# A graph-attention layer with residual and layer norm: the value products of a group of graphs gathered in one block, the fourth output product and its layer norm moved into the next group's time

## The chip, the cores and the metric

The kernel runs on one core of a Trainium2 chip. The metric is the device time of one execution in microseconds (us); lower is better. The times of before are those of three runs, and one further execution was profiled.

## The reference

64 graphs of 128 nodes with 384 features. Attention has 12 heads of 32 features, the adjacency matrix is added to the logits as a bias, and the result is added to the input and layer-normalised:

```python
q = (x @ Wq.T).reshape(B, N, 12, 32)
k = (x @ Wk.T).reshape(B, N, 12, 32)
v = (x @ Wv.T + bv).reshape(B, N, 12, 32)
a = einsum('bnhd,bmhd->bhnm', q, k) * 384**-0.5 + adj[:, None]
a = where(all(a == 0, axis=-1)[..., None], -inf, a)   # rows of zeros give zero output
o = einsum('bhnm,bmhd->bnhd', nan_to_num(softmax(a)), v).reshape(B, N, 384)
y = x + o @ Wo.T + bo
out = (y - mean(y)) / sqrt(var(y) + 1e-5)             # over the 384 features
```

## The kernel before

**Tiling.** The 64 graphs are 16 groups of 4 (`GB = 4`). The 384 features are 3 chunks of 128, each of which holds 4 heads. A unit is one graph with one chunk, so a group has 12 units, and unit u is graph u % 4 of chunk u // 4. A body handles one group g in 3 steps, step s being chunk s. Bodies 0, 1, 15 and the end are written out; bodies 2 to 14 are one loop.

**Precision.** Each operand of a projection is split into a high and a low part, and a projection is three passes (high by high, low by high, high by low) of three matmuls each, nine in all. For queries and keys the third pass reads the low part of the transposed input, `xT_lo`.

**Engines.** TensorE (PE) computes everything that is a product. VectorE (DVE) takes the logits out of PSUM (`minus_logits`, L464), takes row maxima of absolute values (L472) and forms the factor of each row (`scale_of_rows`, L478 and L485); it adds the bias to v (L503), the residual to y (L523), makes the low part of the attention output (`low_oT`, L494), the high part of the next group's input (`round_xT`, L510), and the layer norm (L532 to L544). ScalarE (ACT) computes the exponentials (L337), copies queries and keys out of PSUM (L347), copies the transposed probabilities (L353) and rounds the attention output (`round_oT`, L360). GpSimd (POOL) scales the probabilities (`scale`, L265), makes `xT_lo` for the next group (`low_xT`, L270), negates adj (L239), adds bo to the rows of x (`add_bo`, L255) and raises the variance to the power -1/2 (L310). SyncE (SP) issues the DMAs in program order.

**Order on PE.** In step s of body g: value products of chunk s - 2 (those of the group before for s < 2), scores of chunk s, the first half of the projections (s = 0: `project_qk` 2 and 3; s = 1: v of graphs 0 to 2; s = 2: `project_out` of graphs 1 to 3 of the group before), the transposes of chunk s - 1, and the second half (s = 0: `project_qk` 4 and 5; s = 1: v of graph 3 and output of graph 0; s = 2: `project_qk` 0 and 1 of the next group). Every engine executes its own list in order, and semaphores tie the lists together.

**Order on POOL and DVE near the change.** In step 1 DVE ends with `round_xT` (three casts) and then `scale_of_rows` of unit 7. POOL scales unit 7 and only then, at the start of step 2, makes the three pieces of `xT_lo`:

```python
if nxt and cur and s == 2:
    for kc in range(NC):
        low_xT(g + 1, kc)
for j in range(GB):
    if cur:
        scale(g, GB * s + j)
```

The third pass of `project_qk(g + 1, 0)` waits for the last of them:

```python
if i == 0 and n == 2:
    pe.wait_ge(xT_lo_done, at(g, NC, NC - 1))
```

**PSUM.** Of the 8 banks four hold scores and transposes (`ps_scores`), one the value products (`ps_oT`), and three (`ps_proj`) the projections, by the tables `QK_BANK`, `V_BANK` and `OUT_BANK`.

Of the kernel before, what the change touches and what calls it, by code (L numbers as in the profile page):

```python
# [14 lines left out]
GB = 4  # L15


def graph_attention(nc, x, xT, adj, wqT, wkT, wvT, woT, bv, bo, out):
# [10 lines left out]
    A_RING, E_RING, PT_RING = 4, 12, 4  # L29
# [4 lines left out]
    with ctx:  # L34
# [56 lines left out]
        V_BANK = (1, 2, 0, 1)  # L91
        OUT_BANK = (2, 0, 1, 2)
# [75 lines left out]
        def _(sp):  # L168
# [32 lines left out]
            def body(g, prev2, prev, cur, nxt):  # L201
                if cur and nxt:
                    sp.wait_ge(xT_hi_done, at(g, NC, NC - 1))
                    sp.wait_ge(xT_lo_done, at(g, NC, NC - 1))
                    load_xT(g + 1)
                    sp.wait_ge(neg_adj_done, at(g, GB, GB - 1))
                    load_adj(g + 1)
                if cur and not nxt:
                    sp.dma_start(x_last[:], x[g * GB:(g + 1) * GB].rearrange("b n d -> n b d")).then_inc(x_last_loaded, 16)
                if prev2:  # L210
                    store(g - 2)
                if cur and nxt:
                    if prev:
                        sp.wait_ge(y_done, at(g - 1, GB, GB - 1))
                    load_x(g)
                if prev and not cur:
                    for b in range(GB):
                        sp.wait_ge(normed, at(g - 1, GB, b))
                        sp.dma_start(out[(g - 1) * GB + b], y_last[:, b]).then_inc(stored, 16)

            def first_group():
                body(0, prev2=False, prev=False, cur=True, nxt=True)

# [4 lines left out]
        def _(pool):  # L228
# [49 lines left out]

            def first_group():
# [41 lines left out]
        def _(act):  # L321
# [27 lines left out]
            def copy_probs_T(g, u):  # L349
                act.wait_ge(transposed, at(g, UNITS, u))  # L350
                if u % GB == 0 and not (known(g, 0) and u == 0):
                    act.wait_ge(values_done, at(g, STEPS, u // GB - 1))
# [3 lines left out]
            def round_oT(g, c, first):  # L356
# [3 lines left out]
                nc.scalar.copy(oT_hi[:, oT_slot(g, c)], ps_oT[:]).then_inc(oT_hi_done, 1)  # L360
# [41 lines left out]
            def body(g, prev2, prev, cur, nxt):  # L402
                for s in range(STEPS):
                    w = chunk_of(g, s - 2, prev, cur)
                    if w and s < 2:
                        round_oT(*w, first=False)
# [7 lines left out]
                    if w and s == 2:  # L414
                        round_oT(*w, first=False)
# [3 lines left out]
                    if cur:  # L419
                        exp_unit(g, GB * s + 2, prev)  # L420
                        if s == 0:
                            copy_qk(g, 4)
                        if s == 2 and nxt:
                            copy_qk(g + 1, 0)
# [9 lines left out]
        def _(dve):  # L434
# [57 lines left out]
            def low_oT(g, c):  # L492
                dve.wait_ge(oT_hi_done, at(g, STEPS, c))
                nc.vector.tensor_tensor(oT_lo[:, oT_slot(g, c)], ps_oT[:], oT_hi[:, oT_slot(g, c)].bitcast(F32), ALU.subtract) \  # L494
# [17 lines left out]
            def first_probs_T(u):  # L512
                dve.wait_ge(transposed, at(0, UNITS, u))
                dve.wait_ge(values_done, at(0, STEPS, u // GB - 1))
# [19 lines left out]
            def mean_and_variance(g, b):  # L534
                dve.wait_ge(w_lo_done["q"], 2)
                dve.wait_ge(stats_done, at(g, GB, b))
# [118 lines left out]
            def body(g, prev2, prev, cur, nxt):  # L655
# [3 lines left out]
                for s in range(STEPS):  # L659
# [3 lines left out]
                    w = chunk_of(g, s - 2, prev, cur)  # L663
                    if w and s < 2:
                        low_oT(*w)
                    if cur:
                        logits_waits(g, s)
                    if cur and s < 2:
                        masked_inverse(*((g, GB - 1) if s else (g - 1, UNITS - 1)))
                    if prev and cur and s == 2:  # L670
                        residual(g - 1, 0, ps_proj[OUT_BANK[0]])
                    if cur:
                        for j in range(GB):
                            minus_logits(g, GB * s + j)
                    if cur and s == 1:
                        v_copy(g, 0)
                        v_copy(g, 1)
                    if prev and cur and s == 2:
                        residual(g - 1, 1, ps_proj[OUT_BANK[1]])
                        residual(g - 1, 2, ps_proj[OUT_BANK[2]])  # L680
                    if cur:
                        absolute_max(g, GB * s)
                        scale_of_rows(g, GB * s)
                    if cur and s == 1:
                        v_copy(g, 2)
                    if prev and cur and s == 2:
                        residual(g - 1, 3, ps_proj[OUT_BANK[3]])
                    if cur:
                        absolute_max(g, GB * s + 1)
                        scale_of_rows(g, GB * s + 1)  # L690
                    if w and s == 2:
                        low_oT(*w)
                    if prev and cur and s == 2:
                        for b in range(GB):
                            statistics(g - 1, b, y)
                    if prev2 and s == 0:
# [3 lines left out]
                    if cur:  # L700
                        absolute_max(g, GB * s + 2)
                        absolute_max(g, GB * s + 3)
                    if prev and cur and s == 2:
                        for b in range(GB):
                            mean_and_variance(g - 1, b)
                        var_plus_eps(g - 1, 0, GB, var_eps_done)
                    if cur and s == 1:
                        v_copy(g, 3)
                    if cur:
                        scale_of_rows(g, GB * s + 2)  # L710
                    if nxt and cur and s == 1:
                        for kc in range(NC):
                            round_xT(g + 1, kc)
                    if cur and (s == 0 or s == 2):
                        inverse_of_sums(g, GB * s + 3)
                    if cur and nxt and s == 1:
# [4 lines left out]
        def _(pe):  # L721
# [73 lines left out]
            def values(g, c, very_first):  # L795
# [3 lines left out]
                if not very_first:  # L799
                    pe.wait_ge(oT_lo_done, at(g, STEPS, c - 1))  # L800
                for b in range(GB):
                    for h in range(HC):
                        ch = (c * HC + h) * HD
                        last = pe.matmul(ps_oT[h * HD:(h + 1) * HD, b * N:(b + 1) * N], v[:, b, ch:ch + HD],  # L804
                                         probs_T[:, b, h], start=True, stop=True)
                last.then_inc(values_done, 1)

            def first_half(g, s, outs=(1, 2, 3)):
# [6 lines left out]
                if s == 1:  # L815
                    for b in range(3):
                        pe.wait_ge(qk_copied, at(g, 2 * NC, 3 + b))
                        project_v(g, b)
                if s == 2:
                    for b in outs:  # L820
                        pe.wait_ge(*((v_done, at(g, GB, b + 1)) if b < 3 else (y_done, at(g - 1, GB, 0))))
# [3 lines left out]
                        project_out(g - 1, b, ps_proj[OUT_BANK[b]])  # L825

            def second_half(g, s, nxt):
                if s == 0:
                    pe.wait_ge(qk_copied, at(g, 2 * NC, 2))
                    project_qk(g, 4)  # L830
                    pe.wait_ge(qk_copied, at(g, 2 * NC, 3))
                    project_qk(g, 5)
                if s == 1:
                    pe.wait_ge(v_done, at(g, GB, 0))
                    project_v(g, 3)
                    if nxt:
                        pe.wait_ge(v_done, at(g, GB, 1))
# [3 lines left out]
                if s == 2 and nxt:  # L841
                    for i in range(2):
                        pe.wait_ge(y_done, at(g - 1, GB, 1 + i))
                        project_qk(g + 1, i)

            def last_out(g, c, graphs):

                pe.wait_ge(oT_lo_done, at(g, STEPS, c))
                for b in graphs:
                    if c == 0:  # L850
                        pe.wait_ge(y_done, at(g - 1, GB, b + 1))
                    project_out(g, b, ps_proj[b], (c,))

            def first_group():
# [22 lines left out]
                for b in range(3):  # L877
                    pe.wait_ge(qk_copied, 4 + b)
# [4 lines left out]
                pe.wait_ge(v_done, 1)  # L883
# [3 lines left out]
                pe.wait_ge(probs_T_done, GB)  # L887
# [3 lines left out]
                for i in range(2):  # L891
                    pe.wait_ge(v_done, 3 + i)
# [6 lines left out]
            def body(g, prev2, prev, cur, nxt):  # L899
# [10 lines left out]
                for s in range(STEPS):  # L910
                    if not nxt and s == 2:
                        scores(g, 2, prev)
                        values(g, 0, very_first=False)
                        first_half(g, 2, outs=(0, 1))
                        pe.wait_ge(logits_done, at(g, UNITS, UNITS - 1))
                        transposes(g, 1)
                        first_half(g, 2, outs=(2,))
                        values(g, 1, very_first=False)
                        first_half(g, 2, outs=(3,))
# [4 lines left out]
                    first_half(g, s)  # L924
# [3 lines left out]
                    second_half(g, s, nxt)  # L928
# [32 lines left out]
```

## Time and profile before

| | |
|---|---|
| median of three runs | 621.28 us (620.84 to 622.83) |
| profiled execution: time, span of its instructions | 623.06 us, 621.0 us |
| busy in the span | PE 607.3 us (98%), DVE 557.7 (90%), ACT 474.5 (76%), POOL 371.4 (60%) |
| mean DMA traffic | 72 GB/s |
| mean granted TensorE clock | 0.993 of 2.4 GHz |

The span runs from the first to the last instruction of the core. A busy share counts what an engine had in execution; weight loads of PE (PEld) overlap its matmuls and are listed apart. A bracket behind a timeline row gives idle time of the engine just before, and what released it.

### The profile page before, as it was taken

The page shows a single profiled execution, that of the slowest core. Times are in us where ns is not written, and L with a number is a line of the kernel's source. Part 1 is how long each engine was busy: PE and PEld are TensorE (multiplying, and loading weights), DVE is VectorE, ACT ScalarE, POOL GpSimd, SP SyncE. Part 2 cuts the span into 40 slices and gives each one's busy share as a digit, 9 for nine tenths or more (in the row PEclk, how much of TensorE's full clock was granted, in tenths as well). Part 3 has the DMA queues.
Part 4 walks back from the last instruction along what each step waited for, and adds up shares of the span by engine and source line. Part 5 has one row for each costly group of instructions (what it writes and reads, how often), then busy time and mean ns, then how long its engine had stood idle before and what let it go on. Part 6 is the DMA issues. An engine that isn't in the chain of part 4 may idle for free.

```text
span 621.0 us, 19057 instructions
## 1 busy us (share of the span) xinstructions
PE 607.3 (98%) x5870; PEld 533.6 (86%) x5870; DVE 557.7 (90%) x2553; ACT 474.5 (76%) x1878; POOL 371.4 (60%) x392
## 2 busy tenths in 40 slices
PE   8998999999999999999999999999999999999995
PEld 6877989889798898988889898898989889898894
DVE  5976999999989998999999989998999999989996
ACT  2987788687868877688787867878688777877891
POOL 1675574666747566574665747566574665837751
PEclk8998999999999999999999999999999999999999
DMA  8220031310313113031310313113031310313102
GB/s 263 102 70 2 2 120 53 119 51 0 118 51 118 51 45 124 0 118 51 118 51 0 118 51 118 51 30 130 9 118 51 106 63 0 118 51 103 52 2 102
DMA packets 30695, 44.99 MB, mean 72 GB/s; under 512 B 1232, under 2 KB 28368, under 8 KB 30672
## 3 DMA queue, kind: packets, MB, share of 16 engines
q1 hardware_dynamic: 30672, 44.70, 21.0%
q8 instruction: 12, 0.20, 0.1%
q14 instruction: 11, 0.09, 0.0%
HBM read 32.11 MB, written 12.58 MB: 72 GB/s over the span
## 4 chain that ended last, share of the span: by engine, by line
PE 95%; DVE 2%; ACT 1%; DMA 1%; issue 1%; SPq 0%; POOLq 0%; POOL 0%; DVEq 0%; ACTq 0%
PE ps_proj L747 31%; PE ps_proj L757 17%; PE ps_proj L767 17%; PE ps_scores L792 14%; PE ps_scores L783 8%; PE ps_oT L804 7%; DVE neg_logits L464 1%; ACT probs L337 1%; DMA xT_raw<-in_xT 1%; PE ps_proj L727 0%; PE ps_proj L731 0%; PE ps_proj L729 0%; ACT xT_hi L367 0%; DVE row_scale L485 0%; ACT q_sb L347 0%
## 5 line engine op out<-in xcount | busy, mean ns | idle before, releaser
L337 ACT ACTIVATE probs<-neg_logits,neg_max 128x128 f32<-128x128 f32 x768 | 300.1, 403 | 97.7 <-DVE neg_max L464 97.5
L265 POOL TENSOR_TENSOR probs<-probs,row_scale 128x512 f32<-128x512 f32 x192 | 203.7, 1064 | 220.5 <-DVE row_scale L485 219.8
L464 DVE CUSTOM_DVE_ANT_0 neg_logits<-ps_scores,neg_adj 128x128 f32<-128x128 f32 x768 | 165.9, 286 | 2.8 <-PE ps_scores L783 2.8
L337 ACT ACTIVATION_READ_ACCUMULATOR probs<-neg_logits,neg_max 128x1 f32 x768 | 153.3, 200 | 0.0
L472 DVE TENSOR_REDUCE abs_max<-neg_logits 128x4 f32<-128x512 f32 x192 | 126.1, 676 | 0.0
L353 ACT COPY probs_T<-ps_scores 128x512 f32<-128x512 f32 x190 | 97.3, 601 | 15.7 <-PE ps_scores L792 15.6
L792 PE MATMUL ps_scores<-ident,probs 128*128 128x128 f32 x768 | 92.4, 274 | 3.1 <-DVE neg_max L464 3.1
L792 PEld LDWEIGHTS ps_scores<-ident,probs 128*128 128x128 f32 x768 | 86.9, 141 | 7.2 <-DVE neg_max L464 4.0
L767 PE MATMUL ps_proj<-wo_hi,oT_hi 128*128 128x384 f32 x189 | 65.9, 349 | 0.0
L767 PE MATMUL ps_proj<-wo_hi,oT_lo 128*128 128x384 f32 x189 | 64.0, 338 | 0.0
L464 DVE DVE_READ_ACCUMULATOR2_ANT neg_max<- 128x1 f32 x768 | 63.9, 83 | 0.0
L767 PE MATMUL ps_proj<-wo_lo,oT_hi 128*128 128x384 f32 x189 | 63.9, 338 | 0.0
L255 POOL TENSOR_TENSOR x_rows<-x_rows,bo_rows 128x384 f32<-128x384 f32 x60 | 58.7, 1008 | 0.0
L270 POOL TENSOR_TENSOR xT_lo<-xT_raw,xT_hi 128x512 fp32r<-128x512 f32 x45 | 57.0, 1293 | 0.1
L783 PE MATMUL ps_scores<-k_sb,q_sb 32*128 32x128 f32 x1536 | 56.3, 283 | 0.7 <-ACT q_sb L347 0.7
L783 PEld LDWEIGHTS ps_scores<-k_sb,q_sb 32*128 32x128 f32 x1536 | 47.2, 186 | 10.7 <-issue 9.6
L494 DVE TENSOR_TENSOR oT_lo<-ps_oT,oT_hi 128x512 fp32r<-128x512 f32 x48 | 33.1, 689 | 23.5 <-ACT oT_hi L360 23.5
L485 DVE SCALAR_TENSOR_TENSOR row_scale<-abs_max,inv_sum 128x4 f32<-128x4 f32 x192 | 47.3, 246 | 6.3
L804 PEld LDWEIGHTS ps_oT<-probs_T,v 128*32 128x32 f32 x1536 | 39.0, 109 | 15.2 <-issue 14.6
L804 PE MATMUL ps_oT<-probs_T,v 128*32 128x128 f32 x1536 | 51.9, 276 | 0.0
L757 PE MATMUL ps_proj<-wv_hi,xT_hi 128*128 128x384 f32 x192 | 46.8, 352 | 0.0
L544 DVE TENSOR_SCALAR y<-y,mean_var,inv_std 128x384 f32<-128x384 f32 x60 | 46.0, 825 | 0.0
(79 smaller groups left out, 1049.0 us busy)
## 6 DMA issues: line engine op xcount, KB each, us to landing
xT_raw<-in_xT SPq DMA_DIRECT2D x15, 768.0 KB, 5.6
x_rows<-in_x SPq DMA_DIRECT2D x15, 768.0 KB, 4.6
out<-y SPq DMA_DIRECT2D x15, 768.0 KB, 3.6
adj_raw<-in_adj SPq DMA_DIRECT2D x16, 256.0 KB, 3.6
xT_raw<-in_xT SPq DMA_DIRECT2D x3, 256.0 KB, 4.4
x_last<-in_x SPq DMA_DIRECT2D x1, 768.0 KB, 6.0
out<-y_last SPq DMA_DIRECT2D x4, 192.0 KB, 2.0
wv_raw<-in_wvT SPq DMA_DIRECT2D x1, 576.0 KB, 7.5
```

The source lines that it names most:

```text
L255: nc.gpsimd.tensor_tensor(x_rows[:, b], x_rows[:, b], bo_rows[:], ALU.add).then_inc(bo_added, 1)
L265: nc.gpsimd.tensor_tensor(e, e, row_scale[:, u % E_RING].unsqueeze(2).to_broadcast([P, HC, N]), ALU.mult).then_inc(probs_scaled, 1)
L337: last = nc.scalar.activation(probs[:, r, h], neg_logits[:, u % A_RING, h], ACT.Exp, scale=-1.0, bias=neg_max[:, r, h:h + 1], accum_out=ex ...
L353: nc.scalar.copy(probs_T[:, u % PT_RING].rearrange("p h n -> p (h n)"), ps_scores[u % GB][:]) \
L464: last = nc.vector.tensor_tensor_reduce(out=neg_logits[:, u % A_RING, h], in0=ps_scores[h][:, b * N:(b + 1) * N], in1=neg_adj[:, b], scale ...
L472: nc.vector.tensor_reduce(abs_max[:, u % E_RING], neg_logits[:, u % A_RING], AX_X, ALU.max, apply_absolute_value=True).then_inc(abs_done, 1)
L747: last = pe.matmul(ps_proj[QK_BANK[i]][:], parts[n][0][:, kc, cols], parts[n][1][:, kc], start=(n == 0 and kc == 0), stop=(n == 2 and kc = ...
L757: last = pe.matmul(ps_proj[V_BANK[b]][:, 0:HID], x_part[:, kc, nodes], w_part[:, kc], start=(n == 0 and kc == 0), stop=(n == 2 and kc == N ...
L767: last = pe.matmul(bank[:, 0:HID], o_part[:, oT_slot(g, kc), nodes], w_part[:, kc], start=(kc == 0 and n == 0), stop=(kc == NC - 1 and n = ...
L783: last = pe.matmul(ps_scores[h][:, nodes], q_sb[head, c, nodes], k_sb[head, c, nodes], start=True, stop=True)
L792: last = pe.transpose(ps_scores[b][:, h * N:(h + 1) * N], probs[:, u % E_RING, h], ident[:])
L804: last = pe.matmul(ps_oT[h * HD:(h + 1) * HD, b * N:(b + 1) * N], v[:, b, ch:ch + HD], probs_T[:, b, h], start=True, stop=True)
```

## The change

All value products of a group but for the first and last groups are computed in one block of 96, at the start of step 1 of the next body; chunk 0 goes to `ps_oT`, chunks 1 and 2 to banks 2 and 1 of `ps_proj`. So scores of steps 0 and 2 follow projections directly. `probs_T` keeps 12 units in place of 4. In step 2 PE computes outputs 1 and 2, then keys of the next group (`project_qk` 0), then the transposes, `project_qk` 1 and output 3. The residual of graph 3, its statistics and the normalisation of all four graphs move to step 0 of the next body; `add_bo` moves from step 0 to step 1, and x is loaded later. ACT computes the exponentials of unit 10 and copies the keys of the next group ahead of the four copies of transposed probabilities in step 2.

```diff
-    A_RING, E_RING, PT_RING = 4, 12, 4
+    A_RING, E_RING, PT_RING = 4, 12, 12
-        V_BANK = (1, 2, 0, 1)
-        OUT_BANK = (2, 0, 1, 2)
+        V_BANK = (0, 2, 1, 2)
+        OUT_BANK = (0, 1, 2, 2)
+        def oT_bank(g, c):
+            return ps_oT if c == 0 or known(g, 0) or known(g, GROUPS - 1) else ps_proj[3 - c]
...
 # SP
+                if prev2 and cur:
+                    sp.wait_ge(y_done, at(g - 2, GB, GB - 1))
+                    load_x(g - 1)
                 if prev2:
                     store(g - 2)
-                if cur and nxt:
-                    if prev:
-                        sp.wait_ge(y_done, at(g - 1, GB, GB - 1))
-                    load_x(g)
...
 # POOL
-                    if prev and cur and s == 0:
+                    if prev and cur and s == 1:
                         for b in range(GB):
                             add_bo(g - 1, b)
...
+                        if prev2 and cur and s == 0 and j == 0:
+                            inverse_deviation(g - 2)
                         if nxt and cur and s == 2 and j == 1:
                             next_adj(g + 1)
-                        if prev and cur and s == 2 and j == 3:
-                            pool.wait_ge(var_eps_done, at(g - 1, 1, 0))
-                            nc.gpsimd.tensor_tensor(inv_std[:], var_eps[:], neg_half[:], ALU.pow).then_inc(inv_std_done, 1)
+                        if cur and not nxt and s == 2 and j == 3:
+                            inverse_deviation(g - 1)
...
 # ACT
-                    w = chunk_of(g, s - 2, prev, cur)
-                    if w and s < 2:
-                        round_oT(*w, first=False)
+                    if (known(g, 1) or not cur) and s < 2:
+                        round_oT(g - 1, s + 1, first=False)
+                    elif prev2 and s == 1:
+                        for c in range(NC):
+                            round_oT(g - 1, c, first=False)
...
+                        if s == 2 and nxt:
+                            exp_unit(g, GB * s + 2, prev)
+                            copy_qk(g + 1, 0)
...
 # DVE
+                    if s == 0 and prev2:
+                        residual(g - 2, 3, ps_proj[OUT_BANK[3]])
...
+                    if s == 0 and prev2:
+                        for b in range(GB):
+                            mean_and_variance(g - 2, b, waited=True)
+                        var_plus_eps(g - 2, 0, GB, var_eps_done)
+                    if s == 2:
+                        for b in range(3):
+                            statistics(g - 1, b, y)
...
 # PE
             def scores(g, c, prev):
                 pe.wait_ge(qk_copied, at(g, 2 * NC, 2 * c + 1))
-                if known(g, GROUPS - 1) and c == 2:
-                    pe.wait_ge(probs_T_done, at(g, UNITS, GB - 1))
+                if c > 1 or prev:
+                    pe.wait_ge(probs_T_done, at(g, UNITS, GB * (c - 1) - 1))
...
+                if c and not one_by_one:
+                    pe.wait_ge(qk_copied, at(g + 1, 2 * NC, 5 - c))
...
-            def first_half(g, s, outs=(1, 2, 3)):
+            def first_half(g, s, nxt, outs=(1, 2)):
...
+                    if nxt:
+                        pe.wait_ge(y_done, at(g - 1, GB, 0))
+                        project_qk(g + 1, 0)
...
                 if s == 2 and nxt:
-                    for i in range(2):
-                        pe.wait_ge(y_done, at(g - 1, GB, 1 + i))
-                        project_qk(g + 1, i)
+                    pe.wait_ge(y_done, at(g - 1, GB, 1))
+                    project_qk(g + 1, 1)
+                    pe.wait_ge(y_done, at(g - 1, GB, 2))
+                    project_out(g - 1, 3, ps_proj[OUT_BANK[3]])
...
-                    if w := chunk_of(g, s - 2, prev, cur):
-                        values(*w, very_first=False)
+                    if known(g, 1) and s < 2:
+                        values(0, s + 1, very_first=False)
+                    elif prev2 and s == 1:
+                        for c in range(STEPS):
+                            values(g - 1, c, very_first=False)
```

## Rows read from the trace of the kernel before

**Rows 1.** The page: the chain that ended last, by engine.

```profile
PE 95%; DVE 2%; ACT 1%; DMA 1%; issue 1%; SPq 0%; POOLq 0%; POOL 0%; DVEq 0%; ACTq 0%
```

**Rows 2.** The waits: who waited for whom, us in total, times, longest.

```profile
PE ps_scores L792 <- DVE neg_max L464: 3.1, 2, 1.9
```

**Rows 3.** PE's timeline, one loop body: start, length (us), line, what, count.

```profile
283.93 1.17 PE L783 MATMUL ps_scores<-k_sb,q_sb 32*128 32x128 f32 x32
...
294.84 1.08 PE L804 MATMUL ps_oT<-probs_T,v 128*32 128x128 f32 x32
295.85 1.17 PE L783 MATMUL ps_scores<-k_sb,q_sb 32*128 32x128 f32 x32
296.95 0.45 PE L767 MATMUL ps_proj<-wo_hi,oT_hi 128*128 128x384 f32 x1
297.24 0.34 PE L767 MATMUL ps_proj<-wo_hi,oT_lo 128*128 128x384 f32 x1
...
301.83 1.91 PE L792 MATMUL ps_scores<-ident,probs 128*128 128x128 f32 x16
303.49 0.94 PE L747 MATMUL ps_proj<-xT_hi,wk_hi 128*128 128x512 f32 x3
304.27 0.86 PE L747 MATMUL ps_proj<-xT_hi,wk_lo 128*128 128x512 f32 x3
304.98 0.86 PE L747 MATMUL ps_proj<-xT_lo,wk_hi 128*128 128x512 f32 x3
...
321.33 1.17 PE L783 MATMUL ps_scores<-k_sb,q_sb 32*128 32x128 f32 x32
```

**Rows 4.** PE's timeline from two moments inside one block of 32 value products.

```profile
283.17 0.84 PE L804 MATMUL ps_oT<-probs_T,v 128*32 128x128 f32 x24
...
283.49 0.51 PE L804 MATMUL ps_oT<-probs_T,v 128*32 128x128 f32 x12
```

**Rows 5.** POOL's timeline in the same body and the next.

```profile
296.84 1.04 POOL L265 TENSOR_TENSOR probs<-probs,row_scale 128x512 f32<-128x512 f32 x1 [0.98 <-DVE row_scale L485]
297.84 3.80 POOL L270 TENSOR_TENSOR xT_lo<-xT_raw,xT_hi 128x512 fp32r<-128x512 f32 x3
...
312.60 3.91 POOL L255 TENSOR_TENSOR x_rows<-x_rows,bo_rows 128x384 f32<-128x384 f32 x4
```

**Rows 6.** DVE's timeline there.

```profile
296.60 0.16 DVE L485 SCALAR_TENSOR_TENSOR row_scale<-abs_max,inv_sum 128x4 f32<-128x4 f32 x1
297.35 0.56 DVE L523 TENSOR_TENSOR y<-ps_proj,x_rows 128x384 f32<-128x384 f32 x1 [0.59 <-PE ps_scores L783]
297.82 0.28 DVE L464 CUSTOM_DVE_ANT_0 neg_logits<-ps_scores,neg_adj 128x128 f32<-128x128 f32 x1
...
314.63 0.94 DVE L485 SCALAR_TENSOR_TENSOR row_scale<-abs_max,inv_sum 128x4 f32<-128x4 f32 x1
```

**Rows 7.** ACT's timeline in step 2: first exponential, copies, exponentials, key copy.

```profile
298.78 0.41 ACT L337 ACTIVATE probs<-neg_logits,neg_max 128x128 f32<-128x128 f32 x1 [3.13 <-DVE neg_max L464]
...
302.51 2.07 ACT L353 COPY probs_T<-ps_scores 128x512 f32<-128x512 f32 x4
304.41 0.45 ACT L337 ACTIVATE probs<-neg_logits,neg_max 128x128 f32<-128x128 f32 x1
...
305.97 0.60 ACT L347 COPY k_sb<-ps_proj 128x512 f32<-128x512 f32 x1
```

**Rows 8.** PE's timeline in bodies 0 and 1, behind its two waits.

```profile
39.07 1.97 PE L792 MATMUL ps_scores<-ident,probs 128*128 128x128 f32 x16 [1.24 <-DVE neg_max L464]
...
50.84 2.56 PE L792 MATMUL ps_scores<-ident,probs 128*128 128x128 f32 x16 [1.91 <-DVE neg_max L464]
...
55.63 0.86 PE L747 MATMUL ps_proj<-xT_lo,wk_hi 128*128 128x512 f32 x3
```

**Rows 9.** Windows: busy time of PE, PEld, DVE, ACT, POOL; PEclk, DMA, GB/s.

```profile
38.00:40.00 2.00, 0.93 (x8) 0.93 (x9) 2.00 (x12) 1.82 (x10) 1.29 (x3) 1.00 0.73 240
...
52.00:53.00 1.00, 1.00 (x8) 1.00 (x7) 1.00 (x3) 1.00 (x4) 0.90 (x2) 0.52 0.00 0
```

More of the change, by code:

```diff
@@ L413, in body @@
                             copy_qk(g, 3)
-                    if w and s == 2:
-                        round_oT(*w, first=False)
+                        if s == 2 and nxt:
+                            exp_unit(g, GB * s + 2, prev)
+                            copy_qk(g + 1, 0)
+                        if s == 2 and not nxt:
+                            round_oT(g, 0, first=False)
                     if t := chunk_of(g, s - 1, prev, cur):
@@ L419, in body @@
                     if cur:
-                        exp_unit(g, GB * s + 2, prev)
+                        if s < 2 or not nxt:
+                            exp_unit(g, GB * s + 2, prev)
                         if s == 0:
                             copy_qk(g, 4)
-                        if s == 2 and nxt:
-                            copy_qk(g + 1, 0)
                         exp_unit(g, GB * s + 3, prev)
@@ L532, in statistics, with mean_and_variance @@
                 nc.vector.bn_stats(stats[:, b], rows[:, b]).then_inc(stats_done, 1)
-            def mean_and_variance(g, b):
-                dve.wait_ge(w_lo_done["q"], 2)
-                dve.wait_ge(stats_done, at(g, GB, b))
+            def mean_and_variance(g, b, waited=False):
+                if not waited:
+                    dve.wait_ge(w_lo_done["q"], 2)
+                    dve.wait_ge(stats_done, at(g, GB, b))
                 nc.vector.bn_aggr(mean_var[:, b], stats[:, b]).then_inc(mean_done, 1)
@@ L662, in body @@
                         continue
[L663 to L668, printed above, removed]
+                    if known(g, 1) and s < 2:
+                        low_oT(0, s + 1)
+                    elif prev2 and s == 1:
+                        for c in range(NC):
+                            low_oT(g - 1, c)
+                    logits_waits(g, s)
@@ L669, in body @@
+                    if s < 2:
                         masked_inverse(*((g, GB - 1) if s else (g - 1, UNITS - 1)))
-                    if prev and cur and s == 2:
+                    if s == 2:
                         residual(g - 1, 0, ps_proj[OUT_BANK[0]])
[L672 to L675, printed above, removed]
+                    for j in range(GB):
+                        minus_logits(g, GB * s + j)
@@ L684, in body @@
-                    if cur and s == 1:
-                        v_copy(g, 2)
[L686 to L693, printed above, removed]
+                    absolute_max(g, GB * s)
+                    scale_of_rows(g, GB * s)
@@ L694, in body @@
+                    if s == 0 and prev2:
+                        statistics(g - 2, 3, y)
+                    if s == 1:
+                        v_copy(g, 2)
+                    if s == 0 and prev2:
+                        dve.wait_ge(stats_done, at(g - 2, GB, GB - 1))
+                    absolute_max(g, GB * s + 1)
+                    scale_of_rows(g, GB * s + 1)
+                    if s == 0 and prev2:
                         for b in range(GB):
+                            mean_and_variance(g - 2, b, waited=True)
+                        var_plus_eps(g - 2, 0, GB, var_eps_done)
@@ L699, in body @@
                             normalise(b, y)
[L700 to L711, printed above, removed]
+                    if nxt and s == 1:
                         for kc in range(NC):
                             round_xT(g + 1, kc)
-                    if cur and (s == 0 or s == 2):
+                    if s == 0 or s == 2:
                         inverse_of_sums(g, GB * s + 3)
-                    if cur and nxt and s == 1:
+                    if nxt and s == 1:
                         scale_of_rows(g, GB * s + 3)
@@ L798, in values @@
                     pe.wait_ge(v_done, at(g, GB, GB - 1))
-                if not very_first:
+                one_by_one = known(g, 0) or known(g, GROUPS - 1)
+                if not very_first and (c == 0 or one_by_one):
                     pe.wait_ge(oT_lo_done, at(g, STEPS, c - 1))
+                if c and not one_by_one:
+                    pe.wait_ge(qk_copied, at(g + 1, 2 * NC, 5 - c))
                 for b in range(GB):
```

71 lines of the change are left out of this document (42 added, 29 removed).

## The prediction

> **What bounds the kernel now.** I read the chain that ended last first: 95% of it is PE [rows 1], so time is saved or lost only where PE's own list becomes shorter or PE waits. The table of waits comes next. PE waits for DVE twice, 3.1 us in all [rows 2], and both waits lie in bodies 0 and 1 [rows 8]; in the loop it never waits. The third view is PE's timeline over one body. A body takes 321.33 - 283.93 = 37.40 us from the scores of chunk 1 to the next scores of chunk 1 [rows 3]. Because the present order has no wait, the question is how much slack each of PE's inputs has, and what slack the new order leaves. For that I read POOL, DVE and ACT around the same moments [rows 5 to 7].
>
> **What the edit removes on PE.** A block of 32 value products takes 295.85 - 294.84 = 1.01 us from its start to the start of the next phase [rows 3]. Inside a block, 12 products take 283.49 - 283.17 = 0.32 us, or 0.027 us each [rows 4], so 32 take 0.87; some 0.14 us of a block is entry and exit. Three separate blocks cost 3.03 us, and one block of 96 costs 1.01 + 64 x 0.027 = 2.75. That is 0.28 us a group. It holds for groups 1 to 14: 14 x 0.28 = 3.9 us gained. Banks change between chunks, but no product is added. Scores now follow projections directly in steps 0 and 2; leaving a projection costs the same in front of scores or of values, so I take nothing more. The other products keep number and form, and only change places.
>
> **What comes earlier: the keys of the next group.** Count from the start of the scores of chunk 1, S1. Before, the scores of chunk 2 start at 295.85 - 283.93 = 11.92; without the value block ahead of them they start at 10.91. The first output starts 1.10 later, at 12.01. One output is nine matmuls of (301.83 - 297.24) / 26 = 0.1765 us, the first of a block 0.29 [rows 3]; two outputs take 0.29 + 17 x 0.1765 = 3.29 and end at 15.30. Now `project_qk` 0 follows, ahead of the transposes and of the fourth output. Its first two passes take 0.70 to 0.71 each [rows 3], so its third pass, the one that reads `xT_lo`, is due at 16.71. Before, it stood at 304.98 - 283.93 = 21.05.
>
> **When `xT_lo` is there.** POOL's three subtractions start at 297.84 and take 3.80 [rows 5]: they end at 301.64, which is 17.71 behind S1. Before, that was 3.34 us early; in the new order it is 1.00 us late. The question is whether it ends earlier too. POOL starts these three right behind the scaling of unit 7 [rows 5], which waits for DVE's row factor at 296.60 [rows 6]. That is the last work of DVE's step 1, whose order the edit leaves alone, and that step starts from the scores of chunk 1, so all of it is anchored to S1. POOL's order there also stays. The earlier scores of chunk 2 don't help: DVE waited 0.59 us for them before [rows 6], and is now still busy with step 1 when they arrive. So POOL's end stays at 17.71. From DVE's end at 296.76 to POOL's start at 296.84 lies 0.08 us of semaphore [rows 5, 6]; I add 0.1 for PE, and the wait is **1.1 us in each of bodies 1 to 14**. Its bounds: 1.0 (no latency) to 1.3 (a weight load of PE in the open as well, and a little contention upstream). 14 x 1.1 = 15.4 us, between 14.0 and 18.2. From that pass to the next S1 all is PE's own work, and it starts late by as much, so nothing gives the wait back.
>
> **`add_bo` moves to step 1.** It is four POOL operations, 3.91 us [rows 5], and it costs nothing directly: POOL is idle there. But DVE's small row-factor operation with two inputs in SBUF, 0.16 us elsewhere, took 0.94 while `add_bo` ran [rows 6], so it can hold DVE up to one POOL operation each time. In step 1 the scaling of unit 3 follows S1 by about 1.6 us, ends at about 2.6, and `add_bo` ends at 6.5; the first row factor of step 1 comes then too, as closely as the rows tell. I take 0 to 0.1, inside the bounds above. In body 15 `add_bo_last` stands behind it, eight operations instead of four: two or three row factors are held up by 0.6 to 0.9 each, of which DVE's short idle times take a part, and I take 1.0 us at the end. The fourth output now waits for the residual of graph 2, since both use bank 2; in body 15 that residual (0.56 us, as in [rows 6]) comes just when the output is due: 0.4 more. Sum for the end 1.4, bounds 0 (both hidden) and 2.5.
>
> **The other moved steps.** In step 0 DVE gains one residual, one statistics, the aggregates and the variance, and loses one `low_oT`; step 1 has three `low_oT`, each behind its value chunk, so its last ends at the same distance from S1 as before. SP now issues x behind the residual of graph 3; x then has over 5 us until POOL adds bo. The normalisation stays in step 0 with POOL quieter. POOL's power now needs the variance in step 0, where it has no other work. These cost nothing because the next wait of PE on each is met at least 0.4 us early: the transposes in step 0 need the logits, which end about 5.0 behind their scores, and come at 5.4. In bodies 0 and 1 I see no change over 0.2 us.
>
> **Sum.** -3.9 + 15.4 + 1.4 = +12.9 us. On the profiled execution that is span 621.0 to 633.9 and time 623.06 to 636.0. That execution was 1.8 us above the median of the runs, 621.28, so for the median **634.2 us**. The likeliest case's own range: -3.9 + 14.0 + 0 = +10.1 to -3.9 + 18.2 + 2.5 = +16.8, so 631.4 to 638.1.
>
> **Rivals.**
> 1. *PE never waits (chance 0.08).* Then 621.28 - 3.9 = 617.4, with the end's 1.4 618.8, faster than before. The point from which it decides: `xT_lo` would have to end 1.1 us earlier behind S1, and ACT's chain of rival 2 0.5 earlier. The high clock and the saturated PE speak for it, the count to 17.71 against it.
> 2. *`xT_lo` is in time, and the copy of the queries decides (0.12).* DVE is free at about 12.8 behind S1, does a residual in 0.47 (297.35 to 297.82), and ACT starts 0.96 behind the first logits [rows 6, 7], at 14.2. Three exponential units at (305.97 - 304.41) = 1.56, a key copy of some 0.5, four copies in 304.41 - 302.51 = 1.90, one more unit and the query copy end at about 23.4. PE would want the next scores at 22.9 (24.0 with the wait above). So ACT alone would cost 0.5 us a body: -3.9 + 6.4 + 1.4 = +3.9, 625.2 us. In the likeliest case this is covered by the `xT_lo` wait, with 0.6 to spare.
> 3. *The wait also costs clock (0.12).* Behind 1.91 us of idle the transposes and the next two passes took 55.63 - 50.84 = 4.79 us [rows 8], where they take 304.98 - 301.83 = 3.15 at full speed [rows 3]: 1.64 more, at a granted clock of 0.52, the 1.2 GHz level [rows 9]. Behind 1.24 us of idle the clock stayed at 1.00 [rows 8, 9]. My 1.1 us is nearer to the second. If half of the 14 waits cost it: +11.5, 645.7; all: +23, 657.
> The Trainium skill, page "TensorE: Matmul & The Clock Gate", section "A second HAM failure mode: psum-queue depth-cycling", says that PE's micro-idles between groups of matmuls can make the clock go down and up again all through a kernel. By that rule the answer would be the 657 of this rival; the 1.24 us row speaks against it, and no row shows such a wait in every body.
>
> **How the numbers follow.** Likeliest case 0.68, rivals 0.08, 0.12, 0.12. The range takes in the likeliest case, rival 2 and the mildest part of rival 3 (a few clock drops): 624 to 641. Left out are rival 1 and most of rival 3, under 0.2. 0.3% (1.9 us) is what a measurement of this kernel can tell from no change. Faster by that is rival 1 and a little more for what I have not seen: 0.10. Within it 0.04, slower 0.86.
>
> **What would show it.** After: blocks of 96 value products in 2.75 us; in each body one PE wait of about 1.1 us in the middle of `project_qk` 0 (a third pass of keys), released by POOL's `xT_lo`; a body of 37.40 - 0.28 + 1.1 = 38.2 us; no PE wait for ACT's query copy; the clock at 1.00 behind the waits. The prediction is wrong if POOL's subtractions end earlier behind the scores of chunk 1 than 17.7 us, or if the waits fall elsewhere.

## The result and the profile after

The changed kernel takes 633.87 us (median of 4 runs, 632.65 to 634.64), the kernel before 621.06 us on the same chip (4 runs, 620.14 to 622.83). The ratio is 1.0202, with a 95% interval of 1.0171 to 1.0233: slower by about 2%, where 634.2 us was forecast. The profiled execution took 634.64 us with a span of 632.9, against 623.06 and 621.0 before.

The chain that ended last answers to [rows 1]. Before it was 95% PE; now more than half lies elsewhere, because in each body it leaves PE for the wait on POOL and goes through POOL, DVE and "issue":

```profile
PE 37%; issue 22%; POOL 18%; DVE 17%; ACT 5%; POOLq 1%; DMA 1%; DVEq 0%; ACTq 0%; SPq 0%
```

The waits of PE, which answer to [rows 2], name it: 14 times, once in each of bodies 1 to 14, for POOL's low parts (12.4 us counted at the matmul, 18.5 at the weight load ahead of it).

```profile
PEld ps_proj L761 <- POOL xT_lo L274: 18.5, 14, 1.3
PE ps_proj L761 <- POOL xT_lo L274: 12.4, 14, 0.9
```

PE's timeline of one body answers to [rows 3]. S1, the start of the scores of chunk 1, is 287.32:

```profile
284.56 1.08 PE L822 MATMUL ps_oT<-probs_T,v 128*32 128x128 f32 x32
285.46 1.93 PE L822 MATMUL ps_proj<-probs_T,v 128*32 128x128 f32 x64
287.32 1.17 PE L797 MATMUL ps_scores<-k_sb,q_sb 32*128 32x128 f32 x32
...
298.22 1.17 PE L797 MATMUL ps_scores<-k_sb,q_sb 32*128 32x128 f32 x32
299.33 0.44 PE L781 MATMUL ps_proj<-wo_hi,oT_hi 128*128 128x384 f32 x1
...
302.55 0.86 PE L761 MATMUL ps_proj<-xT_hi,wk_hi 128*128 128x512 f32 x3
303.25 0.86 PE L761 MATMUL ps_proj<-xT_hi,wk_lo 128*128 128x512 f32 x3
305.00 0.97 PE L761 MATMUL ps_proj<-xT_lo,wk_hi 128*128 128x512 f32 x3 [0.89 <-POOL xT_lo L274]
305.80 1.91 PE L806 MATMUL ps_scores<-ident,probs 128*128 128x128 f32 x16
...
325.53 1.17 PE L797 MATMUL ps_scores<-k_sb,q_sb 32*128 32x128 f32 x32
```

The body is 325.53 - 287.32 = 38.21 us. The 96 value products take 287.32 - 284.56 = 2.76, against 3 x 1.01 before. The scores of chunk 2 start at 10.90 behind S1. The third pass of the keys would start 0.70 behind the second, at 303.95, and starts at 305.00: a wait of 1.05 us. The bracket says 0.89, since a matmul's modelled end lies past the start of the next. The delayed pass then takes 305.80 - 305.00 = 0.80 us, where the first pass takes 0.70, so one such wait costs about 1.15 us in all. The clock is at its upper level, 2.4 GHz, behind it (PEclk, the last number but two):

```profile
306.00:307.00 1.00, 1.00 (x11) 1.00 (x10) 0.97 (x4) 1.00 (x5) 0.91 (x1) 1.00 0.83 147
```

POOL, DVE and ACT in that body answer to [rows 5 to 7]:

```profile
300.16 1.04 POOL L269 TENSOR_TENSOR probs<-probs,row_scale 128x512 f32<-128x512 f32 x1 [0.98 <-DVE row_scale L499]
301.16 3.79 POOL L274 TENSOR_TENSOR xT_lo<-xT_raw,xT_hi 128x512 fp32r<-128x512 f32 x3
```

```profile
299.92 0.16 DVE L499 SCALAR_TENSOR_TENSOR row_scale<-abs_max,inv_sum 128x4 f32<-128x4 f32 x1
300.27 0.56 DVE L537 TENSOR_TENSOR y<-ps_proj,x_rows 128x384 f32<-128x384 f32 x1 [0.19 <-issue]
...
304.12 1.02 DVE L537 TENSOR_TENSOR y<-ps_proj,x_rows 128x384 f32<-128x384 f32 x2
```

```profile
310.28 0.57 ACT L356 COPY q_sb<-ps_proj 128x512 f32<-128x512 f32 x1
```

The low parts end at 304.95, 17.63 behind S1, and PE's pass starts 0.05 later. DVE no longer waits for scores there (0.19 us, where it was 0.59), and takes up the residual right after its step 1: it is now a little late itself. Its logits of chunk 2 end at 304.2, 16.9 behind S1. The query copy ends at 310.85, and PE takes up the next scores at 311.33.

The whole difference in three stretches, from the starts of the scores of chunk 1 in bodies 1 and 15 and the last instruction:

| | before | after | difference |
|---|---|---|---|
| start to body 1 | 59.53 | 58.16 | -1.37 |
| 14 bodies | 523.60 | 534.77 | +11.17 |
| body 15 to the end | 37.88 | 39.92 | +2.04 |
| span | 621.01 | 632.85 | +11.84 |

The shorter start is not the moved work's. From the first scores of all to body 1 it takes 46.62 us before and 46.76 after. But those scores start at 12.91 us before and at 11.40 after, because TensorE's clock was at the 1.2 GHz level during the first projections of the profiled execution of before (PEclk 0.50 from 8 to 11 us). From 9 to 10 us, before and then after:

```profile
9.00:10.00 1.00, 1.00 (x4) 0.77 (x3) 0.27 (x1) 0.00 (x0) 1.00 (x3) 0.50 1.07 392
```

```profile
9.00:10.00 1.00, 1.00 (x6) 0.81 (x5) 0.00 (x0) 0.00 (x0) 0.76 (x2) 1.00 1.05 387
```

### The profile page after: what moved, and what is told of

The parts are those of the page before. It is cut to its first block, busy times and chain, and to the rows that moved or that the text cites. A ratio compares the mean times of both kernels' runs of the same rounds, so it can differ in the third digit from the quotient of the medians.

```text
span 632.9 us, 19037 instructions
## 1 busy us (share of the span) xinstructions
PE 604.9 (96%) x5870; PEld 532.7 (84%) x5870; DVE 542.6 (86%) x2553; ACT 475.3 (75%) x1878; POOL 373.7 (59%) x392
## 4 chain that ended last, share of the span: by engine, by line
PE 37%; issue 22%; POOL 18%; DVE 17%; ACT 5%; POOLq 1%; DMA 1%; DVEq 0%; ACTq 0%; SPq 0%
PE ps_proj L761 15%; POOL probs L269 9%; PE ps_proj L771 6%; PE ps_scores L806 6%; DVE neg_logits L478 5%; POOL x_rows L259 4%; POOL xT_lo L274 4%; PE ps_scores L797 3%; DVE abs_max L486 3%; PE ps_proj L781 3%; ACT probs L346 2%; PE ps_proj L822 2%; DVE y L537 2%; ACT probs_T L363 2%; DVE xT_hi L525 2%
## 5 line engine op out<-in xcount | busy, mean ns | idle before, releaser
L346 ACT ACTIVATION_READ_ACCUMULATOR probs<-neg_logits,neg_max 128x1 f32 x768 | 149.9, 195 | 0.0
L499 DVE SCALAR_TENSOR_TENSOR row_scale<-abs_max,inv_sum 128x4 f32<-128x4 f32 x192 | 40.5, 211 | 36.8 <-PE ps_scores L797 31.3
L761 PE MATMUL ps_proj<-xT_lo,wk_hi 128*128 128x512 f32 x141 | 42.0, 405 | 12.4 <-POOL xT_lo L274 12.4
L492 DVE RECIPROCAL inv_sum<-exp_sum 128x4 f32<-128x4 f32 x192 | 32.5, 169 | 23.5 <-ACT probs L346 23.5
L761 PEld LDWEIGHTS ps_proj<-xT_lo,wk_hi 128*128 128x128 f32 x141 | 25.3, 188 | 23.5 <-POOL xT_lo L274 18.5
L771 PE MATMUL ps_proj<-wv_hi,xT_lo 128*128 128x384 f32 x192 | 43.9, 337 | 0.0
```

The lines of the kernel that those rows point to most:

```text
L346: last = nc.scalar.activation(probs[:, r, h], neg_logits[:, u % A_RING, h], ACT.Exp, scale=-1.0, bias=neg_max[:, r, h:h + 1], accum_out=ex ...
L761: last = pe.matmul(ps_proj[QK_BANK[i]][:], parts[n][0][:, kc, cols], parts[n][1][:, kc], start=(n == 0 and kc == 0), stop=(n == 2 and kc = ...
L771: last = pe.matmul(ps_proj[V_BANK[b]][:, 0:HID], x_part[:, kc, nodes], w_part[:, kc], start=(n == 0 and kc == 0), stop=(n == 2 and kc == N ...
```

## The experiments

The theory under test: the third key pass waits in each body for low parts whose time is tied to S1, and every us of that is paid in full. The rivals: other moved work is what costs; ScalarE's query copy would decide once the low parts are early; the waits also cost clock.

**1. The low parts ahead of the scaling of unit 7.**

```diff
-                    if nxt and cur and s == 2:
-                        for kc in range(NC):
-                            low_xT(g + 1, kc)
                     for j in range(GB):
+                        if nxt and cur and s == 1 and j == 3:
+                            for kc in range(NC):
+                                low_xT(g + 1, kc)
```

> The changed kernel with one move: POOL makes the three low parts of the next group's input ahead of the scaling of unit 7 (step 1), not behind it. Theory (each of 14 bodies waits 1.05 us for these parts, which POOL finishes 17.7 us behind the scores of chunk 1 where they are due at 16.7): they now end at 15.2 to 15.8 and that wait is gone. What is left by ACT's chain (query copy at 23.4, scores due at 22.9) is 0.5 us a body, and VectorE's row factor of unit 7, which has both inputs in SBUF, can be held up behind a POOL subtraction by up to 1.2 us, which delays the logits of chunk 2 and with them ACT: 0.5 to 1.5 us a body, 625 to 639 us, with the wait standing at the scores of chunk 0 or at the transposes and no longer in the keys. Rival A (the wait for the low parts is all of the loss, nothing stands behind it): 618 to 620. Rival B (the loss comes from the other moved work, not from this wait): 633 to 635 with the wait for low parts gone from the trace.

Measured: 655.22 us, ratio 1.0547 (1.0504 to 1.0589), body 39.67 us. The wait for the low parts is gone, as the theory had it, and the time is 21 us worse than that of the changed kernel and 16 us above the range that it expected. PE's timeline, the two places at which it waits now, and DVE's:

```profile
314.66 1.96 PE L806 MATMUL ps_scores<-ident,probs 128*128 128x128 f32 x16 [0.98 <-DVE neg_max L478]
...
321.41 1.17 PE L797 MATMUL ps_scores<-k_sb,q_sb 32*128 32x128 f32 x32 [1.11 <-ACT q_sb L356]
```

```profile
306.48 3.04 DVE L525 CAST xT_hi<-xT_raw 128x512 fp32r<-128x512 f32 x3
...
309.63 1.05 DVE L499 SCALAR_TENSOR_TENSOR row_scale<-abs_max,inv_sum 128x4 f32<-128x4 f32 x1
```

POOL beside it, and then the casts in the changed kernel:

```profile
307.76 4.15 POOL L274 TENSOR_TENSOR xT_lo<-xT_raw,xT_hi 128x512 fp32r<-128x512 f32 x3
```

```profile
297.85 1.94 DVE L525 CAST xT_hi<-xT_raw 128x512 fp32r<-128x512 f32 x3
```

POOL's subtractions now run beside DVE's three casts, which take 3.04 us where they took 1.94, and the row factor takes 1.05 where it took 0.16. Together that is 2.0 us, 0.2 of which comes out of idle time; DVE is later in step 2 by the rest, so the logits and with them the transposes and ScalarE's chain are late. I had counted the row factor and forgotten the casts. Rival A (nothing stands behind the wait) falls: something stands close behind it. Rival B, with 633 to 635 us, doesn't hold either.

**2. The same, with the casts on ScalarE.**

```diff
 # ACT, end of step s
+                        if s == 1 and nxt:
+                            for kc in range(NC):
+                                round_xT(g + 1, kc)
 # DVE
-                    if nxt and s == 1:
-                        for kc in range(NC):
-                            round_xT(g + 1, kc)
```

> The same move, and the three casts to the high part of the next group's input go from VectorE to ScalarE, behind its exponentials of unit 7. Theory: the casts take 1.9 us out of VectorE's step 1, so it is free when the scores of chunk 2 arrive (12.4 behind the scores of chunk 1 in place of 12.8), logits and ACT's chain come 0.4 us earlier, the low parts end at about 16.2 (due at 16.7). PE waits 0 to 0.2 us a body: 618 to 621 us, body 37.1 to 37.3. Rival A (it is ScalarE that bounds step 2, and 1.7 us more work on it delays the query copy): 622 to 630 with PE waiting for the query copy. Rival B (loss from elsewhere): 633 or more.

Measured: 624.09 us (10 runs, 621.71 to 625.29), ratio 1.0038 (1.0015 to 1.0062), body 37.44. That is 9.8 us less than the changed kernel. PE waits in the bodies for one thing only (the longest of the 13 waits, 0.7 us, lies ahead of them, at 11.19 us):

```profile
PE ps_scores L803 <- ACT q_sb L356: 4.8, 13, 0.7
```

```profile
341.58 1.17 PE L803 MATMUL ps_scores<-k_sb,q_sb 32*128 32x128 f32 x32 [0.34 <-ACT q_sb L356]
```

The last output matmul ahead of it starts at 340.91, and where nothing is waited for the scores start 0.27 later (experiment 7, below), here at 341.18. So the wait costs 0.40 us in this body, though its bracket says 0.34, and 0.39 on average: 37.44 less the 37.05 of experiments 6 and 7. Rival A of this run holds, and the theory's 618 to 621 misses. It is the second wait that the prediction's rival 2 described, near its 0.5; but ScalarE has three casts more here, and the logits come earlier, so it is not the same case.

**3. The low parts one POOL addition later.**

```diff
                     if nxt and cur and s == 2:
+                        nc.gpsimd.tensor_tensor(late[:], bo_rows[:], bo_rows[:], ALU.add)
                         for kc in range(NC):
```

> The changed kernel with one more POOL addition of 128x384 (1.0 us, result not used) ahead of the low parts in each of 14 bodies. Theory: each us by which the low parts come later is paid in full, as nothing gives it back: wait 2.05 in place of 1.05, body 39.2, 14 x 1.0 = +14 us, 648 us (646 to 650). Rival A (the wait is covered in part by another wait behind it, such as the query copy): +3 to +10, 637 to 644. Rival B (a longer wait also costs clock): over 652, with a granted clock under 0.97.

Measured: 645.84 us, ratio 1.0397 (1.0355 to 1.0439), granted clock 0.995, just under the 646 to 650 expected, as the addition took less than the 1.0 us assumed:

```profile
305.64 0.83 POOL L310 TENSOR_TENSOR late<-bo_rows 128x384 f32<-128x384 f32 x1
306.43 3.77 POOL L275 TENSOR_TENSOR xT_lo<-xT_raw,xT_hi 128x512 fp32r<-128x512 f32 x3
```

```profile
310.25 0.96 PE L763 MATMUL ps_proj<-xT_lo,wk_hi 128*128 128x512 f32 x3 [1.64 <-POOL xT_lo L275]
```

The low parts start 0.79 later, and the body grew from 38.20 to 38.96, by 0.76: paid in full but for 0.03. 14 x 0.76 = 10.7 us; the medians differ by 12.0. Neither rival holds.

**4. The keys back behind the transposes.**

```diff
 # PE: first_half, s == 2
-                    if nxt:
-                        pe.wait_ge(y_done, at(g - 1, GB, 0))
-                        project_qk(g + 1, 0)
 # second_half, s == 2, nxt
+                    pe.wait_ge(y_done, at(g - 1, GB, 0))
+                    project_qk(g + 1, 0)
                     pe.wait_ge(y_done, at(g - 1, GB, 1))
                     project_qk(g + 1, 1)
```

> The changed kernel with the keys of the next group back behind the transposes of chunk 1, everything else as changed. The low parts are then due at about 18.4 behind the scores of chunk 1 and are in time. Theory: this doesn't help, since VectorE ends the logits of chunk 2 at 16.7 and the transposes, which take over their banks, would now be due at 15.3: PE waits 1.4 us for VectorE instead, and ScalarE, whose list has the key copy ahead of the transposed probabilities, ends the query copy 0.9 us late: body 39.0 to 39.5, 645 to 652 us. Rival (the place of the keys is the whole fault): 618 to 622.

Measured: 661.33 us (2 runs), ratio 1.0649 (1.0602 to 1.0697), body 40.16. The low parts are in time, and PE waits for DVE and for ScalarE:

```profile
315.18 1.96 PE L806 MATMUL ps_scores<-ident,probs 128*128 128x128 f32 x16 [1.61 <-DVE neg_max L478]
...
324.12 1.12 PE L797 MATMUL ps_scores<-k_sb,q_sb 32*128 32x128 f32 x29 [1.23 <-ACT q_sb L356]
```

The mechanism is the expected one, but the two waits were put too low, at 1.4 and 0.9 us. Together they cost 40.16 - 37.05 = 3.1 us a body, and the time is 9 us above the stated range. The place of the keys ahead of the transposes is no fault of the change: it fills time in which the logits are not ready.

**5. bo of the last group in step 0 of body 15** (with a semaphore of its own for these additions, on which the last residuals wait).

```diff
-                    if cur and not nxt and s == 1:
+                    if cur and not nxt and s == 0:
                         for b in range(GB):
                             add_bo_last(b)
```

> The changed kernel with bo added to the last group's rows in step 0 of body 15 (a semaphore of its own), where only step 1 had it. Theory (VectorE's row factors with both inputs in SBUF wait for POOL's additions in step 1 of body 15; 2.0 us of the end are due to it and to the fourth output's wait): the end, from the scores of chunk 1 of body 15, takes 38.0 to 38.5 us in place of 39.9, the bodies stay at 38.2, time 632.0 to 632.6. Rival (the end is longer for another reason): 39.9 stays, 633.9.

Measured: 633.82 us (4 runs, 631.87 to 635.31), ratio 1.0207 (1.0174 to 1.0239). That is above the 632.0 to 632.6 expected, and times that spread by 3.4 us can't tell a difference of 1.3; the profile can. From S1 of body 15 to the last instruction it takes 38.57 us in place of 39.92, the bodies stay at 38.2. So the rival falls. The row factors of that body in the changed kernel, all three of which take 0.16 in experiment 5:

```profile
599.47 0.98 DVE L499 SCALAR_TENSOR_TENSOR row_scale<-abs_max,inv_sum 128x4 f32<-128x4 f32 x1
...
601.62 0.77 DVE L499 SCALAR_TENSOR_TENSOR row_scale<-abs_max,inv_sum 128x4 f32<-128x4 f32 x1
...
605.32 1.03 DVE L499 SCALAR_TENSOR_TENSOR row_scale<-abs_max,inv_sum 128x4 f32<-128x4 f32 x1
```

1.35 of the 2.04 us of the end are due to this. The other 0.7 are two waits that PE has in experiment 5 too and did not have before:

```profile
611.10 1.08 PE L823 MATMUL ps_oT<-probs_T,v 128*32 128x128 f32 x32 [0.15 <-DVE oT_lo L509]
612.66 0.44 PE L782 MATMUL ps_proj<-wo_hi,oT_hi 128*128 128x384 f32 x1 [0.47 <-DVE y L538]
614.35 1.91 PE L807 MATMUL ps_scores<-ident,probs 128*128 128x128 f32 x16
```

Behind S1 of body 15 this value block starts at 18.34 (before: 18.13), and the transposes behind the output at 21.59 (before: 20.82). So 0.2 us come from a low part of the attention output that DVE makes late, and about 0.5 from the residual for which the fourth output waits.

**6 and 7. ScalarE copies the queries ahead of its last exponentials; and with the fifth experiment's edit.** From experiment 2:

```diff
+                        if s == 2 and nxt:
+                            copy_qk(g + 1, 1)
                         exp_unit(g, GB * s + 3, prev)
...
-                        if s == 2 and nxt:
-                            copy_qk(g + 1, 1)
```

> The kernel with casts on ScalarE and the low parts ahead, and now ScalarE copies the queries of the next group ahead of its exponentials of unit 11, not behind them. Theory (in that kernel PE waited 0.3 us a body for the query copy alone): the wait is gone, the body is PE's own work, 37.40 - 0.28 = 37.12 us, 14 x 0.33 = 4.6 us less than its parent, 619.0 to 620.0 us. Rival A (the exponentials of unit 11 come later and hold the next step's row factor, logits or transposes): body 37.3 to 37.8, 622 to 628. Rival B (three blocks in one save nothing in a loop without waits): body 37.4, 623.5.

> The two before together: casts on ScalarE, low parts ahead, query copy ahead, bo of the last group in step 0. Theory: body 37.12 and the end 38.0 to 38.4 us, so 14 x 0.28 = 3.9 us less than before in the bodies and at most 0.5 more at the end: 617.5 to 618.3 us, ratio 0.994 to the kernel before. Rival: no better than the one without the last part, 619.5.

Measured: 617.94 us (12 runs, 615.94 to 619.98), ratio 0.9950 (0.9932 to 0.9968), and with both 616.67 us (6 runs, 615.11 to 618.10), ratio 0.9928 (0.9905 to 0.9951). Both beat both kernels, and both lie below the range that was expected for them, by 1.1 and 0.8 us, since the body is 37.05 us in each and not 37.12 (14 x 0.07 = 1.0). PE waits for nothing in bodies 2 to 14. In the timeline of experiment 7 the third pass of the keys follows the second after 0.70, the transposes follow it after 0.70, and the next scores start 0.27 behind the last output matmul:

```profile
318.33 1.17 PE L804 MATMUL ps_scores<-k_sb,q_sb 32*128 32x128 f32 x32
...
330.36 0.44 PE L788 MATMUL ps_proj<-wo_hi,oT_hi 128*128 128x384 f32 x1
...
333.58 0.86 PE L768 MATMUL ps_proj<-xT_hi,wk_hi 128*128 128x512 f32 x3
334.28 0.86 PE L768 MATMUL ps_proj<-xT_hi,wk_lo 128*128 128x512 f32 x3
334.98 0.86 PE L768 MATMUL ps_proj<-xT_lo,wk_hi 128*128 128x512 f32 x3
335.68 1.91 PE L813 MATMUL ps_scores<-ident,probs 128*128 128x128 f32 x16
337.34 0.94 PE L768 MATMUL ps_proj<-xT_hi,wq_hi 128*128 128x512 f32 x3
338.12 0.86 PE L768 MATMUL ps_proj<-xT_hi,wq_lo 128*128 128x512 f32 x3
...
340.91 0.34 PE L788 MATMUL ps_proj<-wo_lo,oT_hi 128*128 128x384 f32 x1
341.18 1.17 PE L804 MATMUL ps_scores<-k_sb,q_sb 32*128 32x128 f32 x32
...
355.39 1.17 PE L804 MATMUL ps_scores<-k_sb,q_sb 32*128 32x128 f32 x32
```

So the change's own gain on PE is real: 37.40 - 37.05 = 0.35 us a body. Of this 0.27 come from the value block. The other 0.07 come from the two outputs ahead of the keys, which take 333.58 - 330.36 = 3.22 us for the 3.29 that the prediction took from [rows 3]; why each of their matmuls is faster by 0.004 us is open. The order of keys and transposes gives nothing: the pass right behind the transposes takes 0.78 us in both kernels, the first key pass before and the first query pass now (338.12 - 337.34).

**8. Three additions ahead of the low parts.** As experiment 3, three times, into separate rows.

> The changed kernel with three POOL additions of 0.75 us each (results not used) ahead of the low parts in each of 14 bodies, where one of them gave a PE wait of 1.71 us before its matmul and a granted clock of 0.995. Theory (the time at which the low parts end is paid in full): 14 x 2.25 = 31.5 us over the changed kernel, 665 us, if the clock holds. Rival (a wait this long, 3.2 us, costs clock: 1.6 us of slower matmuls each time as in body 1): up to 14 x 1.6 = 23 us more, 680 to 690 us, granted clock near 0.93.

Measured: 696.47 us (2 runs), ratio 1.1214 (1.1175 to 1.1254), granted clock 0.943. The additions take 2.40 us. At full clock the body would be 38.20 + 2.4 = 40.6; it is 42.7 on average (42.1 and 43.2 in turn). The slower clock accounts for the rest, 2.1 us a body, so the rival holds, but with a price above its 1.6, and the time is 6 us above its range of 680 to 690:

```profile
334.35 1.65 PE L764 MATMUL ps_proj<-xT_lo,wk_hi 128*128 128x512 f32 x3 [3.19 <-POOL xT_lo L275]
335.80 3.62 PE L809 MATMUL ps_scores<-ident,probs 128*128 128x128 f32 x16
339.06 1.42 PE L764 MATMUL ps_proj<-xT_hi,wq_hi 128*128 128x512 f32 x3
```

```profile
337.00:338.00 1.00, 1.00 (x7) 1.00 (x6) 0.16 (x1) 0.73 (x2) 1.00 (x4) 0.50 0.95 399
```

The sixteen transposes take 339.06 - 335.80 = 3.26 us, where they take 1.66 [rows 3], and the window's PEclk is 0.50, the 1.2 GHz level.

## Why the prediction was right, and which term was off

- **What the edit removes** (0.28 us a group, 14 times): the block of 96 takes 2.76 us for the 2.75 of the sum, a saving of 0.27. Experiments 6 and 7 show it as time once nothing waits, with 0.07 more from the outputs ahead of the keys, so PE's own list is shorter by 0.35.
- **What comes earlier**: scores of chunk 2 at 10.90 (10.91 worked out), first output at 12.01, keys at 15.23 (15.30), third pass due at 16.63 (16.71).
- **When `xT_lo` is there**: 17.63 (17.71). That DVE's step 1 and POOL behind it stay tied to S1 is what the step rests on, and the rows after bear it out: DVE's last row factor starts at 12.60 behind S1, and at 12.67 before.
- **The wait**: the pass starts 1.05 us late, and by the slower pass behind it the wait costs 38.20 - 37.05 = 1.15 us a body for the 1.1 of the sum. Bodies: +11.17 us measured for 15.4 - 3.9 = +11.5. This is closer than the terms are: the gain was put 0.07 too low and the cost 0.05 too low, and the two nearly cancel. That nothing gives it back is shown by experiment 3 (0.76 us of body for 0.79 of delay), and that removing it alone is not enough by experiments 1 and 4.
- **The end, the term that was mis-sized**: +2.04 us for +1.4. Experiment 5 puts 1.35 of it on bo of the last group in step 1, for which the prediction took 1.0: three row factors were held up, by 0.8, 0.6 and 0.9 us, and the idle time took less of that than I had thought. The fourth output's wait was about 0.5 for 0.4, and 0.2 for the late low part was not in the sum.
- **Outside the sum**: the start of this profiled execution was 1.4 us shorter than that of before. All of it lies ahead of the first scores, where the clock was at 1.2 GHz from 8 to 11 us in the execution before and at 2.4 GHz in the one after. That lower clock makes the spans differ by 11.8 where the sum says 12.9; the medians differ by 12.8.
- **The rivals**: rival 2's query copy ends at 23.53 behind S1 (23.4 worked out), 0.5 ahead of PE, so it was covered, as stated. Uncovered it cost 0.39 us a body in experiment 2, with casts on ScalarE beside it, and far more where DVE was held up. Rival 1 needed three more moves (low parts, casts, query copy) and took form in experiments 6 and 7. Rival 3 did not come about: the clock was 1.00 from S1 of body 1 to body 15 in the changed kernel. The Trainium skill, page "TensorE: Matmul & The Clock Gate", section "A second HAM failure mode: psum-queue depth-cycling", has micro-idles take the clock down and up through a kernel; with waits of 1.05 us a body (the changed kernel) and 1.64 (experiment 3) the trace disagrees, with 3.19 (experiment 8) it agrees.

The premise of rival 3, that a wait of 1.91 us costs clock, holds only in some executions. The wait in body 1 is there in every kernel. The clock fell to 1.2 GHz behind it in eight of the ten profiled executions, the changed kernel's among them, and stayed at 2.4 GHz in those of experiments 2 and 6. The changed kernel first, then experiment 6:

```profile
49.38 3.63 PE L806 MATMUL ps_scores<-ident,probs 128*128 128x128 f32 x16 [1.91 <-DVE neg_max L478]
```

```profile
51.00:52.00 1.00, 1.00 (x7) 1.00 (x6) 1.00 (x3) 0.99 (x3) 0.90 (x2) 0.50 0.00 0
```

```profile
49.35 1.97 PE L812 MATMUL ps_scores<-ident,probs 128*128 128x128 f32 x16 [1.91 <-DVE neg_max L487]
```

```profile
51.00:52.00 1.00, 1.00 (x7) 0.87 (x6) 1.00 (x3) 1.00 (x4) 0.91 (x2) 1.00 0.00 0
```

From the first scores to S1 of body 1 it takes 45.07 us in experiment 6 and 46.76 in the changed kernel, so up to 1.7 us of a difference between two executions can be this alone. It doesn't touch the comparison of the bodies. The two profiled executions before and after both have the low clock behind this wait, and differ in that of the first projections.

Not settled: why the outputs ahead of the keys are 0.07 us shorter, and what decides whether the clock falls behind the wait in body 1.

## What to carry to other kernels

Where the bound engine never waits, list for each input how early it is, and subtract from that what an edit takes out of the engine's list or moves ahead: 3.34 us of slack in front of the third key pass became -1.0 by moves of 4.3 us, for a gain of 0.35. Then look for the next input behind the one that is late: here three (low parts, logits, query copy) stood within 1.1 us of the moment at which PE would want them. Making one of them early by letting POOL run beside VectorE's casts held up the other two, and the kernel became 21 us slower.

## What the runs showed that I had not expected

- VectorE's three casts of 128x512 from SBUF to SBUF take 1.94 us beside one POOL scaling, and 3.04 with POOL's subtractions behind it (experiment 1), while the reciprocal of 128x4 stays at 0.16.
- TensorE kept its clock through one wait of 1.64 us in every body (granted clock 0.995), and fell to 1.2 GHz behind one of 3.19 us in every body (0.943), at a further 2.1 us a body. Behind the same single wait of 1.91 us it fell in eight profiled executions and held in two.
- A POOL addition of 128x384 with the same tensor as both inputs, written to a third, takes 0.8 us (experiments 3 and 8). `add_bo`, with two different inputs and written over one of them, takes 1.0 [rows 5]. Which of the two differences makes it was not tried.
